# Counting edges on TensorE: code tables in one piece for each chunk, and additions a tick later

## The diff under test

The code one-hots of a batch are stored chunk after chunk instead of interleaved, and each chunk's are made by one `tensor_scalar` that compares with the code and multiplies by the value, so the separate multiply of the lane one-hots goes; the code and value tables become float32. Two chunks' counts lie side by side in one PSUM bank (two banks, so four chunks' counts at once); TensorE checks the additions only at even chunks, VectorE adds a chunk two ticks after it was counted and waits for both counts of a bank. The offset table is made only for the groups that are counted.

```diff
+    LAG = 2
...
-            return p.t0 + counted(final_group(b), dense) - p.c0 + 2 if built else 0
+            return p.t0 + counted(final_group(b), dense) - p.c0 + LAG + 1 if built else 0
...
-        code_tab = sb("code_tab", [P, NC], bf16)
-        val_tab = sb("val_tab", [P, NC], bf16)
-        c_off = sb("c_off", [1, CHUNKS * GROUPS], i32)
+        code_tab = sb("code_tab", [P, NC])
+        val_tab = sb("val_tab", [P, NC])
+        c_off = sb("c_off", [1, NC], i32)
...
-        iota_code = sb("iota_code", [P, CODES, HB], bf16)
+        iota_code = sb("iota_code", [P, CODES], bf16)
...
-            "p (l k) -> p l k", k=HB) for i in range(2)]
+            "p (k l) -> p k l", k=HB) for i in range(2)]
...
-        p_cnt = [p_all[:, 2 + i, 0:CODES] for i in range(2)]
+        CNT_BANKS = 2
+        p_cnt = [[p_all[:, 2 + i, k * CODES:(k + 1) * CODES] for k in range(2)] for i in range(CNT_BANKS)]
...
+                at_least(dve, k_cnt, HB * (batch - 2) + (HB if step == 0 else step + 1))
                 if step == 0:
-                    at_least(dve, k_cnt, HB * (batch - 1))
                     dve.tensor_tensor(lane_hot[i][:, :, :], iota_lane[:, :, :],
                                       lane_tab[:, c:c + HB].unsqueeze(1).broadcast_to([P, P, HB]),
-                                      ALU.is_equal).then_inc(k_lane, 1)
-                elif step < 3:
-                    at = slice((step - 1) * CODES // 2, step * CODES // 2)
-                    dve.tensor_tensor(code_hot[i][:, at, :], iota_code[:, at, :],
-                                      code_tab[:, c:c + HB].unsqueeze(1).broadcast_to([P, CODES // 2, HB]),
                                       ALU.is_equal)
-                else:
-                    dve.wait_ge(k_lane, batch + 1)
-                    dve.tensor_tensor(lane_hot[i][:, :, :], lane_hot[i][:, :, :],
-                                      val_tab[:, c:c + HB].unsqueeze(1).broadcast_to([P, P, HB]),
-                                      ALU.mult).then_inc(k_hot, 1)
+                dve.tensor_scalar(code_hot[i][:, step, :], iota_code[:, :], code_tab[:, c + step:c + step + 1],
+                                  val_tab[:, c + step:c + step + 1], ALU.is_equal, ALU.mult).then_inc(k_hot, 1)
...
-                dve.wait_ge(k_cnt, i + 1)
+                dve.wait_ge(k_cnt, i // 2 * 2 + 2)
...
-                dve.tensor_tensor(into, into, p_cnt[i % 2].rearrange("p (g w) -> p g w", w=CW), ALU.add).then_inc(k_add, 1)
+                dve.tensor_tensor(into, into, p_cnt[i // 2 % CNT_BANKS][i % 2].rearrange("p (g w) -> p g w", w=CW), ALU.add).then_inc(k_add, 1)
...
-                        if 1 <= at <= plan.n_chunks:
-                            add_counts(plan.c0 + at - 1)
+                        if LAG <= at < plan.n_chunks + LAG:
+                            add_counts(plan.c0 + at - LAG)
...
-                pe.wait_ge(k_hot, c // HB + 1)
-                at_least(pe, k_add, c - 1)
+                pe.wait_ge(k_hot, c + 1)
+                if c % 2 == 0:
+                    at_least(pe, k_add, c - 2 * CNT_BANKS + 2)
                 i, k = c // HB % 2, c % HB
-                nc.tensor.matmul(p_cnt[c % 2], lane_hot[i][:, :, k], code_hot[i][:, :, k], start=True, stop=True
+                nc.tensor.matmul(p_cnt[c // 2 % CNT_BANKS][c % 2], lane_hot[i][:, :, k], code_hot[i][:, k, :], start=True, stop=True
```

More of the change, by code:

```diff
@@ L299, in make_plan @@
         p.stage_of = {b: block0 + i for i, (_, b, _, _) in enumerate(p.stages)}
-        p.ticks = max([p.product_ticks, at + 2] + [t + 4 for t in p.adds] + [t + 10 for t in p.finish_at])
+        p.ticks = max([p.product_ticks, until + LAG, at + 2] + [t + 4 for t in p.adds] + [t + 10 for t in p.finish_at])
         return p
@@ L409, in gnn_program @@
         s_lo = hot_space[0:1, 0:LO].rearrange("o (q s) -> o q s", q=CHUNKS)
-        s_loi = hot_space[0:1, LO:2 * LO].bitcast(i32)
-        s_off = hot_space[0:1, 2 * LO:3 * LO].bitcast(i32)
+        s_loi = hot_space[0:1, LO:LO + NC].bitcast(i32)
+        s_off = hot_space[0:1, 2 * LO:2 * LO + NC].bitcast(i32)
         place = [sb(f"place{i}", [P, WIN]) for i in range(3)]
@@ L505, in gnn_program @@
         s_mark = sem("s_mark")
-        k_lane = sem("k_lane")
         k_hot = sem("k_hot")
@@ L767, in _ @@
                             for m in range(MIXED_B[0]):
-                                if chunks_for(0, m) + 2 == t:
+                                if chunks_for(0, m) + LAG + 1 == t:
                                     store_counts(m)
@@ L820, in _ @@
                       allow_small_or_imprecise_dtypes=True)
-            pool.iota(iota_code[:, :, :], pattern=[[1, CODES], [0, HB]], base=0, channel_multiplier=0,
+            pool.iota(iota_code[:, :], pattern=[[1, CODES]], base=0, channel_multiplier=0,
                       allow_small_or_imprecise_dtypes=True).then_inc(s_const, 1)
@@ L1137, in _ @@
             dve.wait_ge(s_lo_out, 2)
-            link(dve.tensor_copy(s_loi[:, :].rearrange("o (s q) -> o q s", q=CHUNKS), s_lo[:, :, :]))
+            link(dve.tensor_copy(s_loi[:, :].rearrange("o (s q) -> o q s", q=CHUNKS), s_lo[:, :, 0:DENSE[1]]))
             link(dve.tensor_scalar(s_off[:, :], s_loi[:, :], 6554, None, ALU.mult))
@@ L1329, in _ @@
                         at = t - plan.t0
-                        if 1 <= at <= plan.n_chunks:
-                            add_counts(plan.c0 + at - 1)
+                        if LAG <= at < plan.n_chunks + LAG:
+                            add_counts(plan.c0 + at - LAG)
                             for m in FOLDS:
-                                if fold_after(m) == plan.c0 + at:
+                                if fold_after(m) == plan.c0 + at - LAG + 1:
                                     fold(m)
```

## The computation

```python
h = relu(layernorm(x))
for Wn, Ws, Wi in layers:                       # two layers
    msg = (h[src] + edge_feats) @ Wn.T
    agg = segment_sum(msg, dst) / maximum(deg, 1)[:, None]
    z = agg + where(iso[:, None], h @ Wi.T, h @ Ws.T)
    h = where(z >= 0, z, SLOPE * z)
out = x + h
```

## The kernel as it stood

| | before |
|---|---|
| time, median of 3 runs | 1,087.54 us (1,085.68 to 1,090.0) |
| profiled execution, its own time / span | 1,086.75 / 1,084.8 us |
| busy: TensorE / VectorE / ScalarE / GpSimd | 916.0 / 666.7 / 532.5 / 661.2 us |
| code one-hots (L1186), 258 | 100.6 us, 390 ns each |
| lane one-hots (L1181), 129 | 52.9 us, 410 ns each |
| multiply by the value (L1191), 129 | 53.3 us, 413 ns each |
| counting matmul (L1496), 516 | 192.0 us, 376 ns each |
| adding the counts (L1214), 516 | 204.1 us, 396 ns each |

### One profiled run, no edit

One profiled execution on the slowest core, in us unless ns is written; L12 is line 12 of the kernel. 1 busy time (PEld: TensorE's weight loads), 2 busy tenths in 40 slices (PEclk: granted clock), 3 DMA queues, 4 the chain that ended last, 5 costly groups with the idle time before them and its releaser, 6 DMA issues. The chain is left out here.

```text
span 1084.8 us, 24685 instructions
## 1 busy us (share of the span) xinstructions
PE 916.0 (84%) x8790; PEld 703.2 (65%) x8790; DVE 666.7 (61%) x2150; ACT 532.5 (49%) x535; POOL 661.2 (61%) x652
## 2 busy tenths in 40 slices
PE   2136889898888989989989996497999999999994
PEld 1113656576665666757766674375788888888883
DVE  5998777885867768878778778567421222222214
ACT  6911524454243452445360732943566667666631
POOL 2068777777777667767764000777777777676600
PEclk9997899998899999989999898698999999999997
DMA  6354867778677686888686330322268777685511
GB/s 163 121 158 132 244 182 226 216 216 220 188 212 225 174 230 184 243 238 239 198 237 182 102 113 25 112 73 73 71 165 234 198 209 213 170 231 174 163 47 35
DMA packets 230510, 185.33 MB, mean 171 GB/s; under 512 B 18994, under 2 KB 206962, under 8 KB 230388
## 3 DMA queue, kind: packets, MB, share of 16 engines
q1 hardware_dynamic: 206702, 138.54, 43.7%
q0 software_dynamic: 20480, 41.98, 15.0%
q10 hardware_dynamic: 3206, 3.20, 1.1%
HBM read 143.88 MB, written 39.77 MB: 169 GB/s over the span
## 5 line engine op out<-in xcount | busy, mean ns | idle before, releaser
L830 POOL DMA_INDIRECT rows_space<-h_rows,idx x640 | 653.7, 1021 | 372.9 <-issue 188.3
L1564 PE MATMUL p_all<-x_space,space 128*128 128x256 bf16 x4500 | 579.2, 278 | 21.0 <-ACT x_space L945 12.7
L1564 PEld LDWEIGHTS p_all<-x_space,space 128*128 128x128 bf16 x4500 | 450.8, 101 | 115.1 <-issue 17.3
L945 ACT ACTIVATE x_space<-space 128x2176 bf16<-128x2176 uint8 x180 | 349.6, 1976 | 40.3 <-PE p_all L1564 25.9
L1214 DVE TENSOR_TENSOR space<-space,p_all 128x238 f32 x516 | 204.1, 396 | 127.3 <-PE p_all L1496 117.3
L1496 PE MATMUL p_all<-hot_space 128*128 128x238 bf16 x516 | 192.0, 376 | 95.4 <-DVE hot_space L1191 51.4
L928 ACT ACTIVATE u_sb<-p_all 128x257 f32<-128x257 f32 (+2 forms) x89 | 28.2, 317 | 270.3 <-PE p_all L1509 257.4
L1496 PEld LDWEIGHTS p_all<-hot_space 128*128 128x128 bf16 x516 | 58.6, 114 | 142.4 <-issue 71.3
L1509 PE MATMUL p_all<-rows_space,hot_space 128*32 128x129 f32 (+1 forms) x2844 | 116.4, 300 | 1.1 <-issue 0.5
L1290 DVE SCALAR_TENSOR_TENSOR y<-p_all,met,mean 128x128 f32<-128x128 f32 x100 | 30.3, 343 | 139.2 <-ACT mean L968 139.0
L1509 PEld LDWEIGHTS p_all<-rows_space,hot_space 128*32 128x32 f32 x2844 | 79.6, 118 | 34.8 <-issue 33.2
(11 more groups left out here) (143 smaller groups left out, 542.4 us busy)
## 6 DMA issues: line engine op xcount, KB each, us to landing
rows_space<-in_edge_attr SPq DMA_DIRECT2D x260, 192.0 KB
count_units<-space SPq DMA_DIRECT2D x24, 1088.0 KB, 9.4
space<-count_units SPq DMA_DIRECT2D x24, 1088.0 KB
rows_space<-h_rows,idx POOLq DMA_INDIRECT x640
h_in<-h_rows SPq DMA_DIRECT2D x50, 128.0 KB
e_in<-e_sums SPq DMA_DIRECT2D x50, 128.0 KB
h_rows<-x_space SPq DMA_DIRECT2D x5, 640.0 KB, 3.3
e_sums<-acc SPq DMA_DIRECT2D x25, 128.0 KB, 3.7
```

Source lines behind the costliest of these rows:

```text
L830: pool.indirect_dma_start(out=to[:, q, :], out_offset=None, in_=h_dram[layer][:, :], in_offset=bass.IndirectOffsetOnAxis(ap=idx[:, s, q:q ...
L945: act.activation(piece_sb[:, n % PIECES, 0:g, half * UNIT_C:(half + 1) * UNIT_C], packed_u8[:, 0:g, at:at + UNIT_C, r], ACT.Copy).then_inc ...
L1564: ins = nc.tensor.matmul(p_prod[mg % 2], h_parts[:, part, GT * r + g, :], piece_sb[:, n % PIECES, g, :], start=(r == 0 and i == 0), stop=( ...
```

## Expected

With TensorE no longer the limit, GpSimd's gathers were to bound the kernel until about 585 us. About 15 us there, 6 us to 650 us and 5 us in layer 1 made 26 us less: 1,062 us, range 1,044 to 1,085.

## Measured

Change in run time: -4.6%.

The changed kernel takes 1,037.81 us (1,036.22 to 1,039.21, four runs) against 1,087.86 us: ratio 0.954, 95% interval 0.9513 to 0.9566, so 50 us less. The direction was forecast; the size (26 us, range down to 1,044 us) was not. The profiled execution took 1,039.1 us, with a span of 1,037.2 us.

What follows compares the result with a forecast made beforehand.

Steps and rivals of the forecast that it cites:

- Where the counting matmul is shorter: Counting matmul on TensorE: reading codes contiguously saves about 100 ns each, or 39 us of TensorE for 388 chunks.
- That TensorE and VectorE hand over with no slack: Counting, 60 to 585 us: TensorE idles 79.0 us, mostly for VectorE; VectorE waits 78.7 us for TensorE.
- That the gathers would take over and give back only 15 us: 60 to 585 us: TensorE stops being the limit, gathers take over; about 15 of GpSimd's 23.4 us waiting comes back.
- From the last gather of layer 0 on: 585 to 650 us, without gathers: 48 chunks at 0.1 us and some idle time give 6 us.
- For layer 1, 5 us were forecast: Second layer's counting, TensorE 99.86 of 133 us busy: about 5 us of the 80 matmuls' 8 us.
- The new VectorE operations: Four tensor_scalar of 200 to 400 ns: between 100 ns less and 100 ns more per chunk, where VectorE has room.
- The way to slower: New VectorE operations hold GpSimd up 0.1 us each; 384 gathers end some 15 us later, about 1,100 us; slower 0.1.

## Looking back

### Why the forecast had the right sign and half the size

**The main cause.** Two parts of the change, worth about the same, made the counting faster. The counting matmul reads its codes without gaps: with that alone in the kernel before, 1,088 us became 1,064 us (ratio 0.9787, 0.9757 to 0.9816). The looser hand-over between TensorE and VectorE took the rest: the changed kernel with the old hand-over took 1,064.19 us and with the new one 1,037.81 us. Inside the hand-over, adding a tick later from shared banks gave 1,064.2 to 1,045.4 us, and waiting for one chunk's code piece instead of all four of the batch the last 7.6 us. Taken in the other order the two give 17.0 and 9.4 us. The new way in which VectorE makes the tables gave nothing beside the shorter matmul and the old hand-over: 1,064.07 us with the old tables, 1,064.19 us with the new ones.

No run has the new hand-over with the old tables, and part of its 26 us may rest on the new ones. With the shorter matmul and the old tables a gather took 1,059 ns and GpSimd waited only 6.4 us for TensorE while layer 0 gathered, so without shorter gathers that stretch (514.7 us) could lose little more than 6.4 us. With the new tables the hand-over took it from 514.9 to 499.8 us, 15.1 us less. So some 9 us of the 26 us (15.1 less 6.4) may need both the hand-over and the tables: an estimate from these rows, not shown.

**Where the counting matmul is shorter: right.** It was forecast to save about 100 ns for a chunk, and its mean fell from 376 to 288 ns, its busy time by 99 ns for a chunk (50.9 us for 516).

**That TensorE and VectorE hand over with no slack: right.** VectorE's wait for the counts fell from 117.3 to 49.7 us over the span. But that each hand-over costs time of its own was not a term of the sum; the forecast went straight to a limit.

**That the gathers would take over and give back only 15 us: the step that failed.** The forecast took GpSimd's 502 us (392.1 us of gathers and 110.0 us of gaps) for a floor under the stretch in which layer 0 gathers, so that no more than its 23.4 us of waiting could go. The stretch shrank by 28 us. 19.3 us of the waiting went, more than the 15 us; and the gathers were no fixed block: their mean fell from 1,054 to 1,024 ns, 394.2 to 382.9 us of busy time in layer 0, while the gaps grew by some 2.5 us. Nor did the gathers set the time once the matmul was shorter. With the old hand-over they took 1,059 ns each beside the old tables and 1,007 ns beside the new ones, and the stretch lasted 514.7 and 514.9 us: the shorter gathers only waited longer for TensorE, 27.7 instead of 6.4 us. So the counting, not the gathers, set the pace there. In the changed kernel the stretch is 499.8 us, below the 504.5 us that before would have left without any waiting. TensorE also got further beside the gathers: 4,707 matmuls in that stretch instead of 4,652, so part of the gain showed up behind the gathers. Whether layer 0's gathers bind the faster kernel is left open: GpSimd waits only 4.1 us there, but TensorE waits for none of their rows in that stretch and 60.3 us for additions.

**From the last gather of layer 0 on: half the size.** 6 us were forecast to the end of layer 0's counting; the time from layer 0's last gather to layer 1's first fell by 12.7 us (89.5 to 76.8 us). TensorE issues 575 matmuls there instead of 630, 55 fewer, and with no less idle time (76.0 - 62.7 = 13.3 us, before 89.0 - 76.4 = 12.6 us): work had moved ahead of the gathers' end. For layer 1, 5 us were forecast and 5.7 us came, but the limit is another one now. The chain of work that ended last, by engine, before and then after:

```profile
PE 29%; DVE 1%; ACT 1%; issue 0%; ACTq 0%; DVEq 0%
```

```profile
PE 26%; POOL 8%; issue 3%; DMA 1%; DVE 1%; ACT 0%; ACTq 0%; DVEq 0%
```

After the change this chain runs through layer 1's gathers, from 634.4 to 744.6 us; before, no gather is on it, as far back as it can be followed (to 749 us). So the gathers did take over, but in layer 1, where the forecast had not put them.

**The new VectorE operations: right that they are no burden.** 200 to 400 ns were estimated, 345 ns came, and VectorE's busy time is 666.7 us in both profiles. The way to slower, gathers held up by 0.1 us each, did not happen.

**A trap in the busy times.** TensorE's busy time fell by 51.0 us and the span by 47.6 us, which reads as if the shorter matmul were everything. With that matmul alone busy time fell by 42.1 us and the span by 23.3 us. The hand-over then took both idle time (184.4 to 172.2 us, span less busy, old and new hand-over) and busy time (878.5 to 865.0 us), in part because matmuls that follow each other closely overlap: the 516 counting matmuls, end to end, would be 150.2 us with the old hand-over (291 ns each) and were busy 147.7 us; with the new one they would be 148.6 us and were busy 141.1 us. The mean granted clock differed as well (0.928 and 0.940), and the runs do not separate its share. The busy difference was no price of one part.

### What to carry to other kernels

Where two engines hand over every tick, a shorter instruction on one of them gives only part of its time: here the kernel got 24 us shorter where TensorE's busy time fell by 42 us, and the looser waits gave another 26 us. Price the hand-over as a term of its own, and find each part's worth by putting one back at a time. A third engine that seems saturated is a floor only if the length of its instructions is fixed; check whether it differs between stretches of the same trace, as it did here (1,054 ns a gather in 60 to 585 us, 177.20 us for 186, or 953 ns, in 783 to 1,060 us).

### What the runs showed of the hardware

The cost of reading with gaps depends on the clock. Counting matmuls in a stretch (count: shortest/median/longest ns, first and last start), 240 to 250 us at a granted clock of 1.00 (2.4 GHz) and 96 to 105.9 us at 0.50 (1.2 GHz), before and after:

```profile
L1496 PE MATMUL p_all<-hot_space x7: 370/372/380, 240.0 to 249.1; 128*128 128x238 bf16 x7
...
L1496 PE MATMUL p_all<-hot_space x7: 370/386/390, 97.4 to 104.3; 128*128 128x238 bf16 x7
```

```profile
L1492 PE MATMUL p_all<-hot_space x7: 265/265/292, 240.7 to 249.3; 128*128 128x238 bf16 x7
...
L1492 PE MATMUL p_all<-hot_space x7: 358/387/407, 97.8 to 105.4; 128*128 128x238 bf16 x7
```

At 2.4 GHz 238 columns read with a step of four bf16 take 372 ns and without gaps 265 ns; at 1.2 GHz they take 386 and 387 ns. So, by the medians of seven matmuls each, the step costs 107 ns at the high level and nothing at the low one. The Trainium skill, "Advanced Engine Details and Errata", section "Memory Cachelines", says that an SBUF read needs at least two hits on a 16-byte line to hide the access. A step of 8 bytes has two elements on a line, so by that rule it would cost nothing; at 2.4 GHz the measurement differs and decides.

VectorE pays for writing with gaps as well: the same `tensor_scalar` takes 345 ns into neighbouring elements and 547 ns into every fourth.

A gather on GpSimd takes a different time with different VectorE work beside it: 1,054 ns before, 1,059 ns with only the matmul changed, 1,007 ns with the new code pieces and the old hand-over, and 1,054 ns with those pieces written with gaps (layer 0's gathers). The Trainium skill, "SBUF — State Buffer", section "Who interferes with whom", says that VectorE operations with two SBUF inputs contend with GpSimd's reads. The new pieces have one tensor input where the old tables had two, and beside them, with the old hand-over, a gather is 47 ns shorter; but pieces written with gaps have one input as well, and beside those it takes the old 1,054 ns. The same section of the Trainium skill has a `tensor_scalar` contend with GpSimd too when it runs in a mode that uses both of VectorE's port pairs, and no run here shows the mode of these pieces. The cause stays open.
